# Decoder layer on one core: another PSUM bank for the turn of x, and two turns moved ahead in TensorE's order

### What is the reference?

```python
x = x + attn(layernorm(x), Wq, Wk, Wv)                       # 16 heads, no causal mask
x = x + xattn(layernorm(x), ctx, mask, rms, q_w, kv_w, out_w)  # rmsnorm, rope, softmax over 375 rows
h = layernorm(x)
gates = softmax((h @ w_red) @ normalized(wg).T)              # 8 experts
e = argmax(gates)
x = x + gates[e] * (gelu(h @ w1[e] + b1[e]) @ w2[e] + b2[e])
```

### What was edited?

The turned x goes to bank 6, where queries and keys and then the values of self-attention are accumulated, and no longer to bank 4, where the cross-attention queries lie; so `x_turn` waits for the copy of the values (`act_v`) and not for the copy of the turned queries (`act_qT`). In TensorE's list `x3_turn` now stands ahead of `q_turn`, and `x_turn` stands ahead of `router_logits`. The lists of the other engines are the same.

```diff
-        xT_ps = b4[:, 0:KC * T].rearrange("p (k t) -> p k t", k=KC)
-        x2T_ps = xT_ps
+        xT_ps = b6[:, 0:KC * T].rearrange("p (k t) -> p k t", k=KC)
+        x2T_ps = b4[:, 0:KC * T].rearrange("p (k t) -> p k t", k=KC)
...
             def x_turn(b):
                 pe.wait_ge(Z["dve_xn1"], b + 1)
-                if not isinstance(b, int) or b > 1:
-                    pe.wait_ge(Z["act_qT"], b - 1)
+                pe.wait_ge(Z["act_v"], b)
...
                 if L_on:
                     out_proj(L)
-                if C_on:
-                    q_turn(C)
                 if R_on:
                     x3_turn(R, C_on)
+                if C_on:
+                    q_turn(C)
+                if N_on:
+                    x_turn(N)
                 if R_on:
                     router_logits(R)
-                if N_on:
-                    x_turn(N)
                 if C_on:
                     cross_max(C, 0, S_on)
```

More of the change, by code:

```diff
@@ L679, in iteration @@
                     out_proj(L)
+                if R_on:
+                    x3_turn(R, C_on)
                 if C_on:
                     q_turn(C)
-                if R_on:
-                    x3_turn(R, C_on)
+                if N_on:
+                    x_turn(N)
                 if R_on:
                     router_logits(R)
-                if N_on:
-                    x_turn(N)
                 if C_on:
```

### What does the profiler show before the change?

The page is one execution under the profiler, slowest core; times in us unless marked ns, Lnnn a source line. Parts: engine busy times, 40 slices in busy tenths (PEclk is TensorE's granted clock), DMA queues, the critical chain, the costliest instruction groups (busy, mean ns, idle before and its releaser), DMA issues.

```text
span 882.1 us, 26360 instructions
## 1 busy us (share of the span) xinstructions
PE 835.4 (95%) x7741; PEld 712.7 (81%) x7742; DVE 502.6 (57%) x1723; ACT 489.5 (55%) x1446; POOL 352.3 (40%) x495
## 2 busy tenths in 40 slices
PE   7799999999999999999999999988999999999993
PEld 6587878777878787878787878777899999999992
DVE  3567777777777777777777777553222222222221
ACT  3566566656665666666666666522444555555540
POOL 2334344434444444345434543312344443344431
PEclk9999999999999999999999999899999999999997
DMA  5234333433343334322222226142111111111110
GB/s 174 76 98 113 100 78 95 115 94 81 93 113 95 86 88 114 94 69 60 71 63 72 58 70 190 42 154 77 44 53 57 52 51 50 55 50 52 49 48 9
DMA packets 42397, 70.68 MB, mean 80 GB/s; under 512 B 15922, under 2 KB 27681, under 8 KB 41986
## 3 DMA queue, kind: packets, MB, share of 16 engines
q1 hardware_dynamic: 36306, 57.45, 24.7%
q0 software_dynamic: 6064, 12.89, 4.9%
HBM read 58.76 MB, written 12.46 MB: 81 GB/s over the span
## 4 chain that ended last, share of the span: by engine, by line
PE 90%; issue 2%; ACT 2%; DVE 1%; DMA 1%; POOL 0%; ACTq 0%; DVEq 0%; POOLq 0%
PE pair L786 14%; PE bank L796 14%; PE bank L586 8%; PE bank L417 7%; PE bank L461 6%; PE pair L537 6%; PE bank L426 5%; PE pair L526 3%; PE pair L519 3%; PE bank L474 3%; PE bank L599 3%; PE pair L541 3%; PE bank L568 3%; PE bank L468 3%; PE pair L509 2%; PE bank L614 2%
## 5 line engine op out<-in xcount | busy, mean ns | idle before, releaser
L829 ACT ACTIVATE arena<-bank 128x224 f32<-128x224 f32 (+3 forms) x323 | 123.2, 391 | 154.7 <-PE bank L461 46.7
L786 PEld LDWEIGHTS pair<-arena 128*128 128x128 f32 x1120 | 130.4, 192 | 3.1 <-ACT arena L829 1.4
L786 PE MATMUL pair<-arena 128*128 128x128 f32 x1120 | 130.9, 275 | 0.9 <-ACT arena L829 0.9
L796 PE MATMUL bank<-mem,arena 128*128 x560 | 126.9, 380 | 2.1 <-ACT arena L1036 1.5
L796 PEld LDWEIGHTS bank<-mem,arena 128*128 128x128 f32 x560 | 103.7, 190 | 15.4 <-issue 2.8
L1036 ACT ACTIVATE arena<-pair,arena 128x128 f32<-128x128 f32 x280 | 76.2, 383 | 60.7 <-PE bank L796 59.1
L1432 POOL TENSOR_SCALAR arena<-arena 112x1 f32<-112x1 f32 x96 | 33.0, 343 | 166.2 <-DVE arena L1065 163.7
L417 PE MATMUL bank<-ident,arena 112*128 112x112 f32 (+3 forms) x546 | 85.6, 270 | 6.9 <-issue 2.6
L1371 DVE COPY arena<-mem 128x1024 f32 x35 | 24.3, 695 | 112.7 <-PE pair L786 111.8
L911 ACT ACTIVATE probx<-pair,arena 125x448 f32<-125x448 f32 x96 | 57.4, 632 | 45.5 <-PE pair L541 45.5
L1461 POOL TENSOR_SCALAR_AFFINE_SELECT mem<-arena 112x896 bf16<-112x896 f32 x64 | 64.5, 1008 | 45.0 <-DVE arena L1120 32.2
(11 more groups left out here) (148 smaller groups left out, 1530.7 us busy)
## 6 DMA issues: line engine op xcount, KB each, us to landing
arena<-in_ctx SPq DMA_DIRECT2D x32, 375.0 KB
ctxT<-in_ctxT SPq DMA_DIRECT2D x32, 375.0 KB, 3.1
mem<-in_w SPq DMA_DIRECT2D x20, 512.0 KB, 7.9
mem<-in_w SPq DMA_DIRECT2D x2, 3072.0 KB, 12.9
mem<-in_x SPq DMA_DIRECT2D x32, 112.0 KB, 6.8
x_rows<-arena SPq DMA_DIRECT2D x32, 112.0 KB, 1.9
x_rows<-mem SPq DMA_DIRECT2D x32, 112.0 KB, 2.0
arena<-in_mask SPq DMA_DIRECT2D x32, 46.9 KB, 3.0
```

Source lines behind the costliest of these rows:

```text
L786: mm = pe.matmul(hT_ps[odd][:, k, :], w1_now[:, c, P * k:P * k + P], xsT[:, c, :], start=(c == 0), stop=(c == KC - 1))
L796: mm = pe.matmul(y_ps, hidT[:, k, :], w2[:, e, FC + k, :], start=(k == 0), stop=(k == FC - 1))
L829: return act.activation(dst, src, ACT.Copy)
```

### How long did it take before?

| | |
|---|---|
| measured time, median of 3 | 889.88 us (889.17 to 892.41) |
| the profiled execution's own time | 883.91 us |
| its span | 882.1 us |
| TensorE (PE) busy | 835.4 us (95%) |
| VectorE (DVE) busy | 502.6 us (57%) |
| ScalarE (ACT) busy | 489.5 us (55%) |
| GpSimd (POOL) busy | 352.3 us (40%) |
| chain that ended last | PE 90%, issue 2%, ACT 2%, DVE 1%, DMA 1% |
| granted TensorE clock | 0.987 |

### Did it help?

Run time went down by 1.2%.

| | before | after |
|---|---|---|
| measured time, median | 889.52 us (884.57 to 892.41) | 876.94 us |
| ratio to before, 95% interval | | 0.9882 (0.9843 to 0.9921) |
| span of the profiled execution | 882.1 us | 874.1 us |
| one iteration of the pipeline | 17.55 us | 17.24 us |

What follows compares the result with a forecast made beforehand. TensorE was taken to bound the attention pipeline. Terms of about 0.15 and 0.1 us were put at 0.15 to 0.25 us an iteration; 0.2 us over 28 iterations gave 889.9 - 5.6 = 884.3 us, range 879.5 to 888.8 us.

Steps and rivals of the forecast that it cites:

- Where the gap comes from and how it is filled: TensorE's 0.45 us wait for ScalarE's x3 copy: the turns fill it, cross maxima up to 0.45 us earlier.
- The earlier copy: ScalarE's copy of x3, with x3 turned first: starts about 0.14 us sooner, half of the 0.55 us of turns being over.
- The slack at the cross scores: Between VectorE's last maximum and the scores' weight load on TensorE: only about 0.15 us is free, after 0.07 us for the signal.
- VectorE's chain: VectorE's list up to the cross scores: earlier logits let their copy start sooner, gaining about 0.1 us an iteration.
- The limit by VectorE: At the cross scores: VectorE's list does not shorten by the turns, so the gap's rest becomes a wait there or at the router's count.
- The base: Whole kernel before the change: 889.9 us, from which the forecast gain of 5.6 us was subtracted.
- the gain if all 0.45 us stayed: Whole kernel: if TensorE kept all 0.45 us of the filled gap, the time would be 12.6 us less.
- The strongest case for no gain: At the cross scores: VectorE's chain already sets the period, earlier turns delay the queries' turn and copy 0.1 us; 890 to 892 us.

### Why the prediction fell short of the gain

The main cause of the measured outcome: TensorE no longer stands idle for 0.45 us ahead of the router's logits in each iteration, where they wait for ScalarE's copy of their turned input (x3), because the turns of the queries and of x now fill that time. Of this, 0.31 us reaches the end of the iteration, which went from 17.55 to 17.24 us. Over the 27 iterations in which the wait stood that is 8.4 us, and the expert block does start 8.6 us sooner in the trace (its first up-projection at 602.11 and not 610.72 us). The span is 8.0 us shorter. The forecast was 884.3 us, and 876.94 us were measured; a gain of 0.2 us an iteration was forecast, and 0.31 us came.

- **Where the gap comes from and how it is filled: right.** The forecast was that x3's turn first lets the copy start sooner, that the other turns cover the rest, and that TensorE reaches the cross maxima up to 0.45 us earlier. It reached them 0.44 us earlier.
- **The earlier copy, mis-sized.** The copy of x3 was to start 0.14 us sooner, with half of the four turns as the reason. Half of their 0.55 us is not 0.14 but 0.28 us, and neither is what two turns cost: six turns take 0.74 us where four take 0.55, so two cost 0.19 us. With x3's turn moved alone the copy started 0.19 us sooner, and the iteration took 17.36 us.
- **The slack at the cross scores: right.** TensorE was said to reach the cross scores 0.15 us after VectorE's maxima would have let it. With x's turn alone ahead of the logits (x in bank 6) the cross scores moved 0.15 us and then stood 0.06 us behind VectorE's last maximum.
- **VectorE's chain, mis-sized: the step that failed.** Earlier logits also shorten VectorE's list up to the cross scores. This was put at about 0.1 us, from the logits copy alone. That copy did start 0.11 us sooner, but the steps up to the expert's pick follow closer too, and the last maximum ends 0.16 us sooner (6.31 and not 6.47 us after the output projection starts). With x's turn alone ahead of the logits, which then come no earlier, the last maximum stayed at 6.48 us and only 0.15 us an iteration was won. With 0.15 us of slack and 0.16 us of shortening the cross scores come 0.31 to 0.32 us sooner; the sum used 0.2 us, though its own two terms, 0.15 and 0.1 us, add up to 0.25. With 0.31 us in its place, over the forecast's 28 iterations, it would have read 889.9 - 8.7 = 881.2 us. That is 3.1 of the 7.4 us by which the forecast missed; the rest comes with the base below.
- **The limit by VectorE: right.** In the changed kernel an extra VectorE copy between the two halves of the maxima, which costs 0.07 us, made the iteration 0.07 us longer, with the scores still 0.06 us behind the last maximum. Of the 0.44 us won at the cross maxima 0.12 us does not reach the cross scores. The forecast expected the rest of the gap as a wait there or at the router's count. In some iterations 0.09 us of it shows instead where TensorE's list turns from one iteration to the next: the second pair of the cross maxima loads 0.44 us after the first, and not 0.35 us, and the router's count starts 3.83 us after the output projection. In others the second pair loads 0.40 us after the first and the count starts at 3.78 us, but the cross scores start 6.36 or 6.37 us after the output projection and the iteration takes 17.23 or 17.24 us in both kinds. So the longer turn is not what holds the scores: VectorE's chain takes whatever TensorE has won beyond it. The Trainium skill, "Advanced Engine Details and Errata", section Control Flow Timing, gives about 51 ns for a branch and 108 ns for one with a compare. The trace can't split the 0.27 to 0.31 us of "issue" ahead of that second load into such parts.
- **The bank: a condition.** With the new order and x still in bank 4 the kernel took 887.87 us where before takes 885.68, at 17.61 us an iteration. x's turn then waits for the queries' copy, and the logits behind it start 0.51 us later than in the changed kernel.
- **The base.** The forecast started from a median of 889.88 us over three executions. In later comparisons the unchanged kernel had medians of 885.68, 885.6 and 886.08 us over 12 to 20 executions. With 885.7 us as the base, 0.31 us in 28 iterations gives 877.0 us, beside the measured 876.94. The iterations account for 8.6 us; of the 12.6 us between the two first medians (889.52 and 876.94) the other 4 us have no place in the traces, whose spans differ by 8.0 us, 0.9%, inside the interval of 0.8 to 1.6%. The changed kernel with an extra VectorE copy that left its iteration at 17.23 us took 876.53 us where the unchanged kernel took 885.6: 9.1 us. So the gain is nearer to 9 than to 12.6 us, and three of the first four executions of the unchanged kernel (889.17 to 892.41 us) lie at the upper end of the later 45 (882.27 to 890.85 us) or above it. Why they do is not shown, as their granted clock is not known. Among 20 later executions the seven at a granted clock of 0.981 to 0.984 took 886.99 to 890.85 us, and the ten at 0.989 or more took 882.27 to 885.84 us. The forecast also named 12.6 us, as the gain if all 0.45 us stayed. That this equals the difference of the first medians is chance: 0.31 us stayed.

The strongest case for no gain, that VectorE's chain already set the period with the whole 0.22 us up to the load as its signal, is refuted: in the changed kernel the same load follows 0.06 us behind the last maximum, and the iteration got shorter.

### What carries over to other kernels?

A small wait that stands in every iteration is worth its size only up to the next chain that closes the loop. Measure both lists from one common event (here the output projection) to the instruction where they meet, and ask how much the change shortens the other list too: here it did by 0.16 us, because it hung on the same result, the logits. The Trainium skill, "Perfetto Trace Analysis", section Optimization Strategy, says to find the gaps on the most contended engine and then what makes its dependencies start sooner; the trace agrees, with 0.45 us of gap found and 0.31 us won. When an order is to be changed, look at which buffer its waits belong to: the same order with x in its old PSUM bank was 0.3% slower than before.

### What was not expected of the hardware?

- In the changed kernel an extra 112x8 copy of 0.16 us on VectorE, behind the expert's pick and so ahead of the loop's turn, cost nothing: the maxima behind it started 4.35 us after the output projection with and without it, and the gap of 0.39 us ahead of them shrank to 0.36 us. The same copy behind the turn cost 0.07 us in full. The first maximum starts 0.74 to 0.75 us after the pick's last instruction ends in all eight traces, whatever TensorE's order, so what holds it hangs on VectorE's own list. The Trainium skill, "Advanced Engine Details and Errata", section Sequencer Loop, describes engine instructions that are read and queued apart from the control instructions, which the sequencer executes itself. By that description the gap would be the sequencer's. The 4.35 us in both runs agree with it, but no run here separates the sequencer from another cause.
- VectorE's signal reaches TensorE's weight load 0.06 us after its last instruction where TensorE is there in time, in five traces. The 0.22 us of the kernel before held 0.15 us in which TensorE was not there yet, though the profile named VectorE as the releaser.
- With the new order and x in its old bank, x's turn waits for ScalarE's copy of the queries. This showed as 13.8 us of "issue" in 25 gaps, 120 to 600 us into the span. The name hid a wait for ScalarE.
